# Sort, attention and second convolution of a graph-and-experts kernel: scatters moved, one-hots fused, close_conv reordered

## The chip, the core and the metric

The kernel runs on one core of a Trainium2 chip. The metric is device time in microseconds, from three runs of the kernel before: median 6406.24, lowest 6404.63, highest 6408.08.

## The reference

Four layers work on 6250 nodes of 256 features (padded to 49 tiles of 128) and 100,000 edges: a graph attention, a mixture of experts, a graph convolution pair with batch normalisation, and a routed mixture of experts. Each adds to `x` and takes a normalised `x`. Cut to what bears on the change:

```python
def reference(x, src, dst, ...):
    edge_index = jnp.stack([src, dst])
    x = x + _L0_gnn_ref(_layernorm(x), edge_index, W, a_l, a_r)      # attention, 4 heads of 64
    x = x + _L0_ffn_ref(_layernorm(x)[None], ...)[0]                 # experts, top 2 of 8
    x = x + _L1_gnn_ref(_layernorm(x), edge_index, W1, g1, b1, W2, g2, b2)
    x = x + _L1_ffn_ref(_layernorm(x)[None], ...)[0]                 # routed experts, gate_w, gate_b
    return x

def _L1_gnn_ref(x, es, W1, g1, b1, W2, g2, b2):
    ...
    def _gcn_conv(x, W, row, col, n_nodes):      # loops added; deg counted over col
        xl = x @ W.T
        dis = jnp.where(deg > 0, deg ** (-0.5), 0.0)
        msg = xl[row] * (dis[row] * dis[col])[:, None]
        return jax.ops.segment_sum(msg, col, num_segments=n_nodes)
    def _batchnorm(x, gamma, beta):
        m = jnp.mean(x, axis=0)
        v = jnp.mean((x - m) ** 2, axis=0)
        return (x - m) * jax.lax.rsqrt(v + EPS) * gamma + beta
    h = jax.nn.relu(_batchnorm(_gcn_conv(x, W1, ...), g1, b1))
    h = _batchnorm(_gcn_conv(h, W2, ...), g2, b2)
    return jax.nn.relu(h + x)
```

## The kernel before

The program is a row of stages, each a block of its own that ends when all engines have ended it: sort, project_heads, attend, close_attention, choose, experts0, conv1, conv_hidden, conv2, close_conv, route, dispatch, experts1, combine. Every engine has its own program; what orders them are semaphores.

**Edges.** The edges are held as 782 columns of 128. `sort` gives every edge a place in the order by source (for attend) and in the order by destination (for the convolutions). Its placement loop (L472 to L491, `factors`, a body for one column, unrolled by eight) builds one-hot matrices on DVE: per column `lo1` (128x128, the low part of the place, L478) and `hot` (128x880, L488), per four columns `dlo` and `dhi` (L484), which count degrees. ACT (`pay`, L543 and L544) multiplies `lo1` by two payloads, and PE (`place`, L654 and L656) adds the products up in PSUM. The order by destination is not made there: each column is sent by one indirect DMA of POOL (128 pairs of int32) to `slots_dst` in DRAM. These 782 scatters are dealt over the stages by constants: `EACH` = 14 per batch in 34 batches in the sort (476, L293), `MIDST` = 7 per group of seven tiles in project_heads (49, L828), `LASTS` = 7 per group in close_attention (49, L1288), and 208 in experts0 (L1530). In the two group stages POOL's queue holds, per group, the reciprocal root of the layer normalisation (`root`, L723, on which DVE's rescaling L703 waits) and then the seven scatters.

**attend** goes over the edges by source in 110 octets of eight columns. POOL gathers eight columns of rows per octet (`fetch`, L1035) into a ring of four octets; PE transposes them (L1065) and reduces, DVE makes one-hots (L1198) and softmax terms, ACT weighs rows (L1128, L1135), and copies the next addresses into `few` (`evict`, L1122).

**experts0**, per group: DVE adds the experts' outputs (L1641), normalises into `xn2`, makes `xs` = `xn2` times `dis` (L1661) and copies it to the accumulator of the convolution (L1665). SP stores `t_x` and then `xn2` when `normed2` says that `xs` is done.

**close_conv** takes the second convolution's sums, `c.acc`. Block 1: DVE scales them by `dis` (L1983), PE sums all rows by a matrix of ones (L1945), DVE subtracts the mean (L1992) and squares (L1994), PE sums the squares (L1956), and a few small steps make one factor per feature (`gam`). Block 2, per group of seven tiles, a loop:

```python
    do(dve.tensor_tensor(x3[:, s], view(g), wide(gam), ALU.mult), 1)
    do(dve.tensor_tensor(x3[:, s], x3[:, s], wide(bet), ALU.add), 2)
    do(dve.tensor_tensor(x3[:, s], x3[:, s], x[:, s], ALU.add), 3)
    do(dve.scalar_tensor_tensor(... scalar=0.0, in1=xr[:, s] ..., op0=ALU.max, op1=ALU.add), 4)
    normalise(dve, lnstep, rooted, g + 1, x3[:, s], xn[:, s], *ln, done=g * LN_STEPS)
    dve.sem_inc(normed, 1)
    dve.wait_ge(given, g + 1)
    dve.tensor_tensor(c.logit[...], psg[...], gb ..., ALU.add).then_inc(taken, 1)
```

`normalise` is statistics (L684 to L694), POOL's root (L723) and the rescaling (L703). SP loads `x` and `xr` two groups ahead, when `normed` frees their buffers, ACT stores `x3` and `xn` and evicts PE's transposes, PE makes the logits (L2091, L2098) after `normed`, and DVE waits for them (`given`) before it goes on.

## Time and profile before

| | |
|---|---|
| median of three runs | 6406.24 us |
| the profiled execution, its span | 6413.55 us, 6411.9 us |
| mean granted TensorE clock | 0.813 |
| PE, DVE, POOL, ACT busy | 4378.6, 3645.3, 3700.1, 2028.7 us |
| attend's gathers, L1035 | 880, 928.7 us busy |
| the convolutions' gathers, L947 | 1664, 1624.2 us busy |
| the sort's scatters, L293 | 476, 591.1 us busy |

The page's busy shares are means over stages with different limits, so none of them says what a change is worth. How to read it: find the stage of a changed line, look which wait ends last in a period of it, and follow the row's bracket, which gives the idle time of an engine just before the instruction and what ended it. The time of the stage's own period is the distance between the starts of the same line in two periods. POOL's spans are rough, and a matmul's end is modelled.

### The profile page before, as it was taken

How to read it: one execution, taken by the hardware profiler on the slowest of the kernel's cores; microseconds unless marked ns; L12 is line 12 of the kernel's file. 1: busy time of each engine (PE TensorE's matmuls, PEld its weight loads, DVE VectorE, ACT ScalarE, POOL GpSimd, SP SyncE). 2: the span in 40 equal slices, each digit the busy share in tenths (PEclk: the TensorE clock that was granted, in tenths of full speed). 3: DMA queues.
4: the chain of work that ended last, by engine and by line, in shares of the span. 5: the costliest groups of instructions: out<-in, count | busy, mean ns of one | idle time of the engine just before them, and what ended most of it. 6: DMA issues, size and time to landing. Idle time of an engine off the chain costs nothing. (4 is left out here: it accounts for less than half of the span.)

```text
span 6411.9 us, 96725 instructions
## 1 busy us (share of the span) xinstructions
PE 4378.6 (68%) x18795; PEld 2935.8 (46%) x18795; DVE 3645.3 (57%) x7985; ACT 2028.7 (32%) x6928; POOL 3700.1 (58%) x3574
## 2 busy tenths in 40 slices
PE   5799965878888874994555555775655555318990
PEld 2455534655665553663443344353434334315660
DVE  8799975888888875454444444224444444520005
ACT  1488852777777760220000000220000000002221
POOL 0677775777777746566777777007777775030004
PEclk9999987899889985997676776787677787559995
DMA  3000004444444464223333334103333334332113
GB/s 108 1 1 1 1 25 116 122 120 121 119 121 119 120 90 149 64 87 94 102 102 103 102 103 99 16 35 104 102 102 103 102 102 73 115 126 95 61 53 126
DMA packets 444765, 561.53 MB, mean 88 GB/s; under 512 B 198917, under 2 KB 340229, under 8 KB 444445
## 3 DMA queue, kind: packets, MB, share of 16 engines
q0 software_dynamic: 154144, 359.82, 21.4%
q1 hardware_dynamic: 258657, 168.89, 9.2%
q10 hardware_dynamic: 31900, 32.09, 1.5%
q8 instruction: 24, 0.39, 0.0%
q14 instruction: 40, 0.33, 0.0%
HBM read 467.78 MB, written 99.17 MB: 88 GB/s over the span
## 5 line engine op out<-in xcount | busy, mean ns | idle before, releaser
L947 POOL DMA_INDIRECT conv_sent<-t_x,conv_few x1664 | 1624.2, 976 | 654.4 <-issue 461.2
L1704 PE MATMUL conv_sum<-conv_sent,conv_oh 128*128 128x256 f32 x3328 | 1249.3, 541 | 959.3 <-DMA conv_sent<-t_x,conv_few 591.9
L1704 PEld LDWEIGHTS conv_sum<-conv_sent,conv_oh 128*128 128x128 f32 x3328 | 851.9, 268 | 1356.1 <-DVE acc_conv L1723 982.1
L1723 DVE TENSOR_TENSOR acc_conv<-acc_conv,conv_sum 128x256 f32 x1664 | 700.5, 421 | 1185.3 <-PE conv_sum L1704 805.6
L1035 POOL DMA_INDIRECT attend_rows<-t_h,attend_few x880 | 928.7, 1055 | 338.2 <-issue 267.3
L1135 ACT ACTIVATE attend_wr<-attend_rows,attend_wr 128x64 f32<-128x64 f32 x3520 | 863.3, 333 | 3.6
L961 ACT COPY conv_few<-idx_d 128x4 int32 (+1 forms) x416 | 80.5, 193 | 2075.4 <-DMA conv_sent<-t_x,conv_few 2075.4
L293 POOL DMA_INDIRECT slots_dst<-sort_few x476 | 591.1, 1242 | 167.6 <-issue 140.5
L1095 PE MATMUL attend_ps_sum<-attend_wr,attend_oh 128*128 128x260 f32 x1760 | 547.7, 440 | 105.8 <-DVE acc_heads L1241 105.8
L654 PE MATMUL sort_acc<-sort_masks,sort_l 128*128 128x440 f16 x3128 | 614.5, 348 | 6.2
L1166 DVE TENSOR_REDUCE attend_pmax<-attend_ps_max 128x4 f32<-128x1024 f32 x440 | 536.4, 1219 | 5.3 <-PE attend_ps_max L1072 2.8
L1095 PEld LDWEIGHTS attend_ps_sum<-attend_wr,attend_oh 128*128 128x128 f32 x1760 | 345.1, 218 | 183.7 <-ACT attend_wr L1135 118.1
L488 DVE TENSOR_SCALAR sort_masks<-iota,sort_ptile 128x880 f16<-128x880 f16 x782 | 382.8, 489 | 0.0
L1072 PE MATMUL attend_ps_max<-attend_keys,sel 128*128 128x256 bf16 x1760 | 307.3, 304 | 85.9 <-DVE attend_pmax L1166 46.7
L654 PEld LDWEIGHTS sort_acc<-sort_masks,sort_l 128*128 128x128 f16 x3128 | 248.2, 97 | 228.6 <-DVE sort_masks L488 21.8
L543 ACT ACTIVATE sort_l<-sort_lo,sort_pay 128x128 f16<-128x128 f16 x782 | 309.1, 395 | 128.7 <-DVE sort_lo L478 128.5
L2337 DVE TENSOR_TENSOR experts_y<-experts_ps_y,experts_b 128x256 f32<-128x256 f32 x64 | 27.1, 424 | 541.1 <-PE experts_ps_y L2301 541.1
L966 DVE TENSOR_TENSOR conv_oh<-iota,loc_d 128x512 f32<-128x512 f32 x416 | 285.6, 687 | 30.1 <-issue 19.2
L544 ACT ACTIVATE sort_l<-sort_lo,sort_pay 128x128 f16<-128x128 f16 x782 | 301.6, 386 | 0.0
L2350 POOL DMA_DIRECT2D slots_out<-experts_y x8 | 7.7, 960 | 483.9 <-DVEq L2340 483.9
L1072 PEld LDWEIGHTS attend_ps_max<-attend_keys,sel 128*128 128x128 bf16 x1760 | 181.0, 115 | 214.9 <-DVE attend_pmax L1166 140.7
L1530 POOL DMA_INDIRECT slots_dst<-experts_few x208 | 227.0, 1091 | 71.3 <-issue 58.5
(472 smaller groups left out, 6242.0 us busy)
## 6 DMA issues: line engine op xcount, KB each, us to landing
attend_line<-locals SPq DMA_DIRECT2D x110, 256.0 KB, 3.4
conv_sent<-t_x,conv_few POOLq DMA_INDIRECT x1664, 2.8
experts_w<-in_L_ffn_w_dram SPq DMA_DIRECT2D x16, 1024.0 KB, 9.9
attend_rows<-t_h,attend_few POOLq DMA_INDIRECT x880, 2.8
slots_in<-zeros SPq DMA_DIRECT2D x1, 8192.0 KB
experts_x<-slots_in SPq DMA_DIRECT2D x8, 1024.0 KB, 5.9
slots_dst<-sort_few POOLq DMA_INDIRECT x476, 2.1
slots_out<-experts_y POOLq DMA_DIRECT2D x8, 896.0 KB, 10.4
```

Source lines behind the costliest of these rows:

```text
L293: pool.indirect_dma_start(out=c.slots_dst[:, :], in_=few[:, s, k, 1:3], in_offset=None, out_offset=bass.IndirectOffsetOnAxis(ap=few[:, s, ...
L488: dve.tensor_scalar(hot[:, k, :], c.iota16[0:EP, :], ptile[:, bass.ds(t, 1)], None, ALU.is_equal).then_inc(onehot, 1)
L543: nc.scalar.activation(l12[:, k, 0, :], lo1[:, k, :], ACT.Copy, scale=pay1[:, bass.ds(t, 1)])
L654: pe.matmul(acc[:, a, 0:HALF], l12[:, k, m, :], hot[:, k, a * HALF:(a + 1) * HALF], start=False, stop=False)
L947: pool.indirect_dma_start(out=ring[:, QUAD * h + k, :], out_offset=None, in_=table[:, :], in_offset=bass.IndirectOffsetOnAxis(ap=few[:, h, ...
L1035: pool.indirect_dma_start(out=row[:, OCT * k + m, 0:TW], out_offset=None, in_=c.t_h[:, :], in_offset=bass.IndirectOffsetOnAxis(ap=few[:, k ...
L1072: last = pe.matmul(ps_max[:, j % 2, h // 2, (h % 2) * 2 * P:(h % 2) * 2 * P + 2 * P], c.sel[:, h, :], keys[:, k % 2, j * 2 * P:(j + 1) * 2 ...
L1095: last = pe.matmul(ps_sum[:, j % 2, 0:HEADS * W], oh[:, OCT * (k % 2) + m, :], wr[:, k % 2, m].rearrange("p h w -> p (h w)"), start=(m % 2 ...
L1135: last = nc.scalar.activation(wr[:, k % 2, m, h, 0:HD], row[:, OCT * k + m, h * HD:(h + 1) * HD], ACT.Copy, scale=wr[:, k % 2, m, h, HD:W])
L1166: dve.tensor_reduce(pmax[:, k % 2, :, 1 + j], ps_max[:, j % 2].rearrange("p b (h e) -> p (b h) e", h=2), AX.X, ALU.max).then_inc(reduced, 1)
L1704: pe.matmul(ps_sum[:, QUAD * (k % 2) + m, 0:D], oh[:, QUAD * k + m, :], sent[:, QUAD * k + m, :], start=True, stop=True).then_inc(scattere ...
L1723: dve.tensor_tensor(here, here, ps_sum[:, QUAD * (k % 2) + m, 0:D], ALU.add).then_inc(added, 1)
```

## The change

Five edits:

1. **Scatters dealt anew.** Sort 33 batches of 13 (429), project_heads 5 per group (35), attend 110, one behind the eight gathers of every octet, close_attention none, experts0 208 as before. In attend ACT copies the column's address and payload into `some` right behind the next gathers' addresses, after a wait for the scatter that used the slot before (`strewn`), and POOL waits for the copy (`listed`).
2. **Low-part one-hots of four columns** in one comparison of 128x512, with the four columns innermost (`each4` holds every lane number four times, `plo16` the places). ACT reads its column with a stride of four and waits once per four columns.
3. **Bias in the experts.** `L1_gnn_b2` is loaded in experts0 (`far`) and added to `xn2` behind the copy of `xs`, one 128x1792 addition per group; `xn2` is stored after it, `t_x` as before. Block 2 of close_conv loses the addition of `bet`.
4. **close_conv block 1.** The scaling goes: ACT writes `ones` times `dis` per tile (`widen`) and PE multiplies by that; DVE scales and subtracts in one operation per tile (`centre`), and ACT squares. SP issues the loads of block 2's first two groups.
5. **close_conv block 2**, unrolled over the groups and in place in `c.acc`: the combination of group g+1 ahead of the rescaling of group g, the logits of group g-1 behind the statistics of group g+1. SP's loads wait for `read`, after the combination.

On DVE in the sort, one block of four columns ahead of the loop (`sort_masks` is `hot`, `sort_plo` the low part). Before:

```order
L478 TENSOR_SCALAR sort_lo<-iota,sort_plo 128x128
L484 TENSOR_TENSOR sort_dlo<-iota,sort_dst_lo 128x512
L484 TENSOR_TENSOR sort_dhi<-iota,sort_dst_hi 128x196
L488 TENSOR_SCALAR sort_masks<-iota,sort_ptile 128x880
L478 TENSOR_SCALAR sort_lo<-iota,sort_plo 128x128
L488 TENSOR_SCALAR sort_masks<-iota,sort_ptile 128x880
L478 TENSOR_SCALAR sort_lo<-iota,sort_plo 128x128
L488 TENSOR_SCALAR sort_masks<-iota,sort_ptile 128x880
L478 TENSOR_SCALAR sort_lo<-iota,sort_plo 128x128
L488 TENSOR_SCALAR sort_masks<-iota,sort_ptile 128x880
```

and now (`sort_turn_at` holds `each4`, `sort_turn_lo` holds `plo16`):

```order
L476 COPY sort_turn_at<-iota 128x512
L484 TENSOR_TENSOR sort_lo<-sort_turn_at,sort_turn_lo 128x512
L488 TENSOR_TENSOR sort_dlo<-iota,sort_dst_lo 128x512
L488 TENSOR_TENSOR sort_dhi<-iota,sort_dst_hi 128x196
L492 TENSOR_SCALAR sort_masks<-iota,sort_ptile 128x880 x4
```

Ten operations become seven per four columns (the copy stands once ahead of all), and three two-input comparisons stand in a row.

On POOL in attend, the body of the loop of octets. Before:

```order
L1032 ISA
L1035 DMA attend_rows<-t_h,attend_few 128x266 x4
L1032 REGISTER_ALU
L1035 DMA attend_rows<-t_h,attend_few 128x266 x4
L1030 REGISTER_ALU
L1032 ISA
```

and now:

```order
L1039 ISA
L1042 DMA attend_rows<-t_h,attend_few 128x266 x4
L1039 REGISTER_ALU
L1042 DMA attend_rows<-t_h,attend_few 128x266 x4
L1047 DMA slots_dst<-attend_some 106672x2
L1037 REGISTER_ALU
```

One scatter stands behind every eight gathers.

On DVE in block 2 of close_conv, the last operations of a group and the first of the next. Before:

```order
L693 TENSOR_TENSOR closeconv_tmp<-closeconv_tmp,closeconv_st 128x7
L694 TENSOR_SCALAR closeconv_tmp<-closeconv_tmp 128x7
L703 TENSOR_SCALAR closeconv_xn<-closeconv_sq,closeconv_mean,closeconv_rstd 128x256 x7
L2056 TENSOR_TENSOR logit<-closeconv_ps_g,closeconv_gb 128x56
L2047 TENSOR_TENSOR closeconv_sq<-acc_conv,closeconv_gam 128x1792
L2048 TENSOR_TENSOR closeconv_sq<-closeconv_sq,closeconv_bet 128x1792
L2049 TENSOR_TENSOR closeconv_sq<-closeconv_sq,closeconv_x 128x1792
L2050 SCALAR_TENSOR_TENSOR closeconv_sq<-closeconv_sq,closeconv_xr 128x1792
L684 BN_STATS closeconv_st<-closeconv_sq 128x6 x7
```

and now:

```order
L699 TENSOR_SCALAR closeconv_tmp<-closeconv_tmp 128x7
L2081 TENSOR_TENSOR logit<-closeconv_ps_g,closeconv_gb 128x56
L2072 TENSOR_TENSOR acc_conv<-acc_conv,closeconv_gam 128x1792
L2074 TENSOR_TENSOR acc_conv<-acc_conv,closeconv_x 128x1792
L2075 SCALAR_TENSOR_TENSOR acc_conv<-acc_conv,closeconv_xr 128x1792
L708 TENSOR_SCALAR closeconv_xn<-acc_conv,closeconv_mean,closeconv_rstd 128x256 x7
L689 BN_STATS closeconv_st<-acc_conv 128x6 x7
```

The rescaling (L703, now L708) has moved behind the next group's three operations, and the logits that follow the statistics are those of the group before.

The diff, cut to its core:

```diff
-MIDST, LASTS = 7, 7
-EACH = 14
+MIDST, WITHIN = 5, 110
+EACH = 13
...
+        plo16 = turn_lo[:, :].bitcast(F16)[:, 0:EC + QUAD]
+        each4 = turn_at[:, :].bitcast(F16)[:, 0:P * QUAD].rearrange("p (v q) -> p v q", q=QUAD)
-        lo1 = sb("lo1", [EP, U, P], F16)
+        lo1 = sb("lo1", [EP, U // QUAD, P, QUAD], F16)
...
             def factors(t, k, turn):
                 dve.wait_ge(spread, t + 1)
-                dve.tensor_scalar(lo1[:, k, :], c.iota16[0:EP, 0:P], plo[:, bass.ds(t, 1)], None, ALU.is_equal
-                                  ).then_inc(place_ready, 1)
                 if k % QUAD == 0:
                     dve.wait_ge(spread, t + QUAD)
                     many = min(QUAD, EC - t) if isinstance(t, int) else QUAD
+                    dve.tensor_tensor(lo1[:, k // QUAD, :, 0:many], each4[:, :, 0:many],
+                                      plo16[:, bass.ds(t, many)].unsqueeze(1).broadcast_to([EP, P, many]), ALU.is_equal
+                                      ).then_inc(place_ready, 1)
...
             def pay(t, k, turn):
-                act.wait_ge(place_ready, t + 1)
+                if k % QUAD == 0:
+                    act.wait_ge(place_ready, (U // QUAD) * turn + k // QUAD + 1)
                 act.wait_ge(spread, t + 1)
-                nc.scalar.activation(l12[:, k, 0, :], lo1[:, k, :], ACT.Copy, scale=pay1[:, bass.ds(t, 1)])
+                nc.scalar.activation(l12[:, k, 0, :], lo1[:, k // QUAD, :, k % QUAD], ACT.Copy, scale=pay1[:, bass.ds(t, 1)])
...
                                                 ).then_inc(gathered[2 * k + h], 16)
+                pool.wait_ge(listed, ROWS * turn + k + 1)
+                pool.sem_inc(passed, 1)
+                pool.indirect_dma_start(out=c.slots_dst[:, :], in_=some[:, k, 1:3], in_offset=None,
+                                        out_offset=bass.IndirectOffsetOnAxis(ap=some[:, k, 0:1], axis=0)
+                                        ).then_inc(strewn[k], 16)
...
+                    at = FIRST * EACH + MIDST * GROUPS + ROWS * turn + k + ROWS
+                    act.wait_ge(strewn[k], 16 * turn + 16)
+                    nc.scalar.copy(some[:, k, :], c.trio[:, :, bass.ds(at, 1)].rearrange("p w a -> p (w a)")
+                                   ).then_inc(listed, 1)
...
-            def body(g, s, j):
-                root(pool, c, lnstep, rooted, passed, g, ln[2], ln[3])
...
-                for n in range(LASTS):
-                    pool.indirect_dma_start(out=c.slots_dst[:, :], in_=few[:, s, n, 1:3], in_offset=None,
...
+            groups(pool, lambda g, s, j: root(pool, c, lnstep, rooted, passed, g, ln[2], ln[3]))
...
-                sp.wait_ge(normed2, g + 1)
+                sp.wait_ge(normed2, 2 * g + 1)
                 sp.dma_start(rows(c.t_x, g, D), xs[:, :, :]).then_inc(stored2, 16)
+                sp.wait_ge(normed2, 2 * g + 2)
                 sp.dma_start(rows(c.xn2, g, D), xn2[:, :, :]).then_inc(stored2, 16)
...
+                dve.tensor_tensor(xn2[:, :, :], xn2[:, :, :], wide(far), ALU.add).then_inc(step2, 1)
...
+                for g in range(2):
+                    sp.dma_start(xr[:, g], rows(c.x2, g, D)).then_inc(xin[g], 16)
+                    sp.dma_start(x[:, g], rows(c.xn2, g, D)).then_inc(xin[g], 16)
...
-                        pe.matmul(ps_m[:, 0:D], c.ones[:, :], c.acc[:, bass.ds((g * UNROLL + k) * D, D)], start=False,
-                                  stop=False)
+                        t = g * UNROLL + k
+                        pe.wait_ge(widened, t + 1)
+                        pe.matmul(ps_m[:, 0:D], factor[:, k, :], c.acc[:, bass.ds(t * D, D)], start=False, stop=False
+                                  ).then_inc(summed, 1)
...
+                        nc.scalar.activation(factor[:, k, :], c.ones[:, :], ACT.Copy, scale=c.dis[:, bass.ds(t, 1)]
+                                             ).then_inc(widened, 1)
...
+                    nc.scalar.activation(sq[:, s].rearrange("p k d -> p (k d)"),
+                                         c.acc[:, bass.ds(g * (UNROLL * D), UNROLL * D)], ACT.Square).then_inc(squared, 1)
...
-                    dve.tensor_tensor(view(g), view(g), dis, ALU.mult).then_inc(scaled, 1)
...
+                        last = dve.scalar_tensor_tensor(out=at, in0=at, scalar=c.dis[:, bass.ds(t, 1)], in1=mean[:, :],
+                                                        op0=ALU.mult, op1=ALU.subtract)
...
-                    dve.tensor_tensor(view(g), view(g), wide, ALU.subtract).then_inc(done2, 1)
-                    dve.wait_ge(done2, g + 1)
-                    dve.tensor_tensor(sq[:, s], view(g), view(g), ALU.mult).then_inc(squared, 1)
...
+            combine_rows(0)
+            statistics(dve, lnstep, view(0), ln[0], ln[1], ln[3], 0)
+            for g in range(GROUPS):
+                s = g % 2
+                if g + 1 < GROUPS:
+                    combine_rows(g + 1)
+                if g >= 2:
+                    dve.wait_ge(stored[s], 32 * (g // 2))
+                    dve.wait_ge(turned, g * UNROLL + UNROLL)
+                rescale(dve, lnstep, rooted, g + 1, view(g), xn[:, s], ln[1], ln[2], g * LN_STEPS)
                 dve.sem_inc(normed, 1)
-                dve.wait_ge(given, g + 1)
+                if g + 1 < GROUPS:
+                    statistics(dve, lnstep, view(g + 1), ln[0], ln[1], ln[3], (g + 1) * LN_STEPS)
+                if g >= 1:
+                    logits(g - 1)
+            logits(GROUPS - 1)
```

## Rows read from the trace of the kernel before

**Rows 1.** Page, costliest groups (busy us, mean ns; idle us before, its releaser).
```profile
L1035 POOL DMA_INDIRECT attend_rows<-t_h,attend_few x880 | 928.7, 1055 | 338.2 <-issue 267.3
```

**Rows 2.** One line's instructions, L293 (duration ns minimum/median/maximum, first and last start us).
```profile
L293 POOL DMA_INDIRECT slots_dst<-sort_few x476: 952/964/7225, 190.4 to 961.2; - x159
```

**Rows 3.** The same view, L478.
```profile
L478 DVE TENSOR_SCALAR sort_lo<-iota,sort_plo x782: 233/241/459, 277.8 to 900.9; 128x128 f16<-128x128 f16 x196
```

**Rows 4.** One line's waits, L654: for whom PE sat idle (us, times).
```profile
  DVE sort_masks L488: 21.8, 67
```

**Rows 5.** Timeline, sort's placement loop (start us, length us, engine; idle before).
```profile
301.94 0.68 DVE L484 TENSOR_TENSOR sort_dlo<-iota,sort_dst_lo 128x512 f16<-128x512 f16 x1
301.98 1.47 POOL L293 DMA_INDIRECT slots_dst<-sort_few  x1 [0.30 <-issue]
...
302.54 0.35 DVE L484 TENSOR_TENSOR sort_dhi<-iota,sort_dst_hi 128x196 f16<-128x196 f16 x1
...
303.17 0.27 DVE L478 TENSOR_SCALAR sort_lo<-iota,sort_plo 128x128 f16<-128x128 f16 x1
...
303.33 0.43 DVE L488 TENSOR_SCALAR sort_masks<-iota,sort_ptile 128x880 f16<-128x880 f16 x1
```

**Rows 6.** Timeline, the sort's end.
```profile
932.12 1.43 SPq L271 DMA_DIRECT2D locals<-sort_masks  x1
...
961.21 0.96 POOL L293 DMA_INDIRECT slots_dst<-sort_few  x1 [0.30 <-issue]
...
968.51 0.06 DVE L742 MEMSET heads_five<- 128x1 f32 x1 [36.79 <-PEq L204]
```

**Rows 7.** One line's landing times, L271.
```profile
DMA to landing us min/median/max: 10.3/10.3/10.3
```

**Rows 8.** One line's waiters and what they waited for, L703.
```profile
  POOL heads_rstd L723: 21.0, 7
...
  POOL close_rstd L723: 10.6, 5
```

**Rows 9.** One line, L1035 (as rows 2), and one of its waits.
```profile
L1035 POOL DMA_INDIRECT attend_rows<-t_h,attend_few x880: 940/946/1935, 1084.9 to 2349.6; - x176
...
  ACT attend_wr L1135: 69.6, 73
```

**Rows 10.** The same view, L1065.
```profile
L1065 PE MATMUL attend_ps_key<-ident,attend_rows x880: 219/219/314, 1095.1 to 2365.1; 128*28 128x128 bf16 x176
```

**Rows 11.** Timeline, attend.
```profile
1705.66 1.22 DVE L1198 TENSOR_TENSOR attend_oh<-iota,loc_s 128x1024 f32<-128x1024 f32 x1
1705.89 1.81 POOL L1035 DMA_INDIRECT attend_rows<-t_h,attend_few  x1 [0.31 <-issue]
```

**Rows 12.** All waits from 1200 to 2300 us (us, times, longest).
```profile
ACT attend_wr L1128 <- DVE attend_sc L1213: 224.4, 95, 2.6
```

**Rows 13.** Timeline, the end of experts0.
```profile
2943.30 1.09 DVE L1665 COPY acc_conv<-experts_xs 128x1792 f32<-128x1792 f32 x1 [0.25 <-DVE experts_xs L1661]
```

**Rows 14.** One line's waits, L1641.
```profile
  PE experts_ps_y L1576: 156.1, 49
```

**Rows 15.** Timeline, DVE, first group of close_conv's second block.
```profile
5490.83 2.02 DVE L2047 TENSOR_TENSOR closeconv_sq<-acc_conv,closeconv_gam 128x1792 f32<-128x1792 f32 x1 [8.91 <-DMA closeconv_x<-xn]
...
5504.78 2.35 DVE L703 TENSOR_SCALAR closeconv_xn<-closeconv_sq,closeconv_mean,closeconv_rstd 128x256 f32<-128x256 f32 x7 [1.70 <-POOL closeconv_rstd L723]
5516.93 0.22 DVE L2056 TENSOR_TENSOR logit<-closeconv_ps_g,closeconv_gb 128x56 f32 x1 [9.80 <-PE closeconv_ps_g L2098]
```

**Rows 16.** One line, L2056 (as rows 2).
```profile
L2056 DVE TENSOR_TENSOR logit<-closeconv_ps_g,closeconv_gb x7: 216/217/217, 5516.9 to 5675.8; 128x56 f32 x6, 128x56 f32<-128x56 f32 x1
```

**Rows 17.** Line groups, 5416 to 5445 and 5440 to 5480 us (columns: rows 1).
```profile
L1945 PE MATMUL closeconv_ps_m<-acc_conv,ones 128*128 (+1 forms) x98 | 24.1, 413 | 1.8 <-DVE acc_conv L1983 1.8
...
L1956 PE MATMUL closeconv_ps_v<-closeconv_sq,ones 128*128 128x256 f32 x96 | 23.9, 405 | 8.6 <-DVE closeconv_sq L1994 8.6
```

**Rows 18.** DMA view, 5480 to 5680 us: GB/s in 40 equal slices.
```profile
GB/s 38 354 340 4 0 46 383 305 0 0 2 309 385 38 0 0 159 380 196 0 0 53 382 298 0 0 1 292 385 56 0 0 253 116 0 0 0 166 205 2
```

More of the change, by code:

```diff
@@ L1914, in close_conv @@
     (loaded, scaled, meaned, squared, used, varied, step, rooted, lnstep, passed, normed, turned, xt_made, given,
-     taken, done2) = (sem(s) for s in ("loaded scaled meaned squared used varied step rooted lnstep passed normed "
-                                       "turned xt_made given taken done2").split())
+     taken) = (sem(s) for s in ("loaded scaled meaned squared used varied step rooted lnstep passed normed "
+                                "turned xt_made given taken").split())
     xin, stored = [sem("xin0"), sem("xin1")], [sem("stored0"), sem("stored1")]
+    widened, summed, read = sem("widened"), sem("summed"), sem("read")
     with ExitStack() as ctx:
@@ L1967, in _, with widen, square @@
                 pool.tensor_tensor(vcol[:, 2:4], vcol[:, 0:2], c.neghalf[:, 0:2], ALU.pow).then_inc(rooted, 1)
+            @block.scalar
+            def _(act):
+                act.sem_inc(summed, UNROLL)
+                def widen(g, s, j):
+                    for k in range(UNROLL):
+                        t = g * UNROLL + k
+                        act.wait_ge(summed, t + 1)
+                        nc.scalar.activation(factor[:, k, :], c.ones[:, :], ACT.Copy, scale=c.dis[:, bass.ds(t, 1)]
+                                             ).then_inc(widened, 1)
+                groups(act, widen)
+                def square(g, s, j):
+                    act.wait_ge(scaled, g + 1)
+                    act.wait_ge(used, g + 1)
+                    nc.scalar.activation(sq[:, s].rearrange("p k d -> p (k d)"),
+                                         c.acc[:, bass.ds(g * (UNROLL * D), UNROLL * D)], ACT.Square).then_inc(squared, 1)
+                groups(act, square)
             @block.vector
@@ L2059, in _, with do, combine_rows @@
-            groups(dve, body)
+            n = [base]
+            def do(ins):
+                ins.then_inc(step, 1)
+                n[0] += 1
+                dve.wait_ge(step, n[0])
+            def combine_rows(g):
+                s = g % 2
+                do(dve.tensor_tensor(view(g), view(g), wide(gam), ALU.mult))
+                dve.wait_ge(xin[s], 32 * (g // 2) + 32)
+                do(dve.tensor_tensor(view(g), view(g), x[:, s], ALU.add))
+                do(dve.scalar_tensor_tensor(out=flat(view(g)), in0=flat(view(g)), scalar=0.0, in1=flat(xr[:, s]),
+                                            op0=ALU.max, op1=ALU.add))
+                dve.sem_inc(read, 1)
@@ L2082, in _ @@
             pe.sem_inc(turned, 14)
-            def body(g, s, j):
-                pe.wait_ge(normed, g + 3)
+            for g in range(GROUPS):
+                s = g % 2
+                pe.wait_ge(normed, g + 1)
+                if g >= 2:
+                    pe.wait_ge(taken, g - 1)
                 for k in range(UNROLL + 1):
```

136 lines of the change are left out of this document (57 added, 79 removed).

## The prediction

> **What bounds the kernel now.** I read the page's list of costliest groups first, then, stage by stage, the waits of the lines that the change touches and the timeline of one period. No engine bounds the whole span, so each part is priced in its own stage.
>
> The columns that the change redistributes are 782 identical scatters on POOL, one column each. The sort sends 476 of them between 190.4 and 961.2, 1.62 us apart [rows 2]; undisturbed, one takes 0.96 with 0.30 ahead of it [rows 6], so 1.26. In the sort's placement loop (782 columns, first one-hot at 277.8, last at 900.9 [rows 3]: 623.1 us, 3.19 per four columns) PE waits 21.8 us in all for DVE's masks [rows 4]; without those waits it would need 601.3, 3.08 per four columns. DVE is therefore the bound by 3%, with PE right behind it. After the loop the stage's end is POOL's: SP has issued the last table by 932.12 + 1.43 [rows 6], which lands 10.3 later [rows 7], at about 943, but scatters go on to 962.2, and project_heads begins at 968.5, after 36.79 us of idle DVE [rows 6].
>
> In project_heads and close_attention DVE waits 21.0 and 10.6 us for POOL's reciprocal roots, which stand in POOL's queue behind seven scatters [rows 8]. In attend the 880 gathers are 928.7 us busy and 338.2 idle [rows 1]: 1266.9 over 110 octets is 11.52 us an octet. Only 69.6 of the idle time is a wait for ACT [rows 9], so POOL has hardly any slack there, and there the change puts 110 scatters. In close_conv's second block (seven groups) every step of a group waits for the one before: DVE is idle 1.70 us for the root, then 9.80 for PE's logits [rows 15], and the first and the last group's logits start at 5516.9 and 5675.8 [rows 16], so a group takes 26.5 us.
>
> **The change part by part.**
>
> *Sort, loop.* Per four columns four one-hots go and one 128x512 compare comes. One old one-hot holds DVE 0.16 us (303.17 to 303.33); the compare of that size which is already there holds it 0.60 (301.94 to 302.54) [rows 5]. DVE's block would then be at most 3.19 - 0.64 + 0.60 = 3.15. Priced as the smaller neighbour, 128x196 at 0.35, it would be 2.90, under PE's 3.08. By the first I save (3.19 - 3.15) x 195.5 = 8 us, by the second the whole wait of PE, 21. The new compare reads the columns' indices four in a row along its innermost axis, where the old one repeats one value, so I lean to the cheap row: **-18**, with 0 and -21 as the ends. The Trainium skill (VectorE: DVE Perf Modes, What auto-detection actually checks) says that a two-input operation runs at double rate if all its tensors are 16-bit with unit step, which the new compare meets and the old one does not; by it the loop becomes PE's and saves 21, by the row of 0.60 it saves 8. ACT now waits once for four columns, and PE's order is the same.
>
> *Sort, tail.* 47 scatters fewer at 1.26 to 1.62 are 59 to 76 us, so POOL would be done at 886 to 903, long before SP. The end is then SP's: 932.12 + 1.43 - 18 + 10.3 = 925.9, and the next stage starts as far behind it as it lagged behind POOL (961.21 + 0.96 to 968.51, 6.3): 932.2, against 968.5. Sort in all: **-36**, between -18 and -40.
>
> *project_heads.* Two scatters fewer per group are 2.5 us, of which DVE can use its wait less the root itself (1.70 [rows 15]): 21.0 - 7 x 1.70 = 9.1. The last group ends behind PE and gains nothing: **-7**, -3 to -9.
>
> *attend.* One scatter per octet: 0.96 + 0.33 (338.2 - 69.6 over the other 807 gaps) = 1.29. It can use up the wait for ACT beyond an ordinary gap, 69.6 - 73 x 0.33 = 45.5, 0.41 an octet. So POOL's octet becomes 11.52 - 0.41 + 1.29 = 12.40, 0.88 more, 97 us over 110. Ahead of that stands a queue: the last gather starts at 2349.6 [rows 9], and PE transposes its rows only at 2365.1 [rows 10]. Of these 15.5 us I take 9 for rows lying ready (an estimate), which are spent before anyone waits. **+88**. Uncertain is a hold: the gather issued inside DVE's 1.22 us compare took 1.81 instead of the usual 0.95 [rows 11], and a mean of 1055 ns [rows 1] against a median of 946 [rows 9] is 0.87 an octet, about one such hold. When POOL sets the pace the two fall otherwise: from no hold (cost near 0) to 1.2 us of it (+125). I keep the trace's 0.87. ACT's new copy, and its wait for the scatter of the same slot, stand behind the copy that releases the next gathers; ACT waits for DVE in nearly every octet, 224.4 us in 95 of them [rows 12], which covers an estimated 0.2 us a copy. Uncovered it is 110 x 0.2 = 22.
>
> *close_attention.* The same waits go: 10.6 less one root of 1.70 for the last group, which nothing covers: **-9**, -5 to -11.
>
> *experts0.* One 128x1792 addition per group on DVE, 2.02 with a gap of 0.04. DVE waits for PE's output 156.1 us over the 49 tiles [rows 14], 3.2 a tile, so six groups cover it. Behind the last group nothing does: the store of the features, so far released ahead of the 1.09 us copy at 2943.30 [rows 13], now waits for that copy and the addition, 3.2 us; with one more small load at the stage's start **+3.5**, +2 to +5. Uncovered in all groups it is 14.
>
> *close_conv, block 1.* The scaling leaves DVE; ACT writes the scaled ones and PE multiplies by them. PE's 98 passes, 24.1 us, follow 1.8 us of waiting for DVE, and in the square pass PE waits 8.6 for it [rows 17]. Of the 8.6 two operations of 2.02, 4.0, are the first group's and stay. The rest goes, since DVE's centrings (seven 256-column operations, 0.29 each by their share of 2.02, and their starts) and ACT's square, an estimated 2, both lie under PE's 3.5 a group (14 of 96 passes in 23.9 us). **-5**; if ACT starts slowly or gives PE less than a tile per 0.49, +3; at best -8.
>
> *close_conv, block 2.* DVE's own work per group is 5490.83 to 5504.78 + 2.35 = 5507.13, less the wait of 1.70: 14.60. Without the bias, 2.06, and with the logits, 0.22 + 0.10, it is 12.86 [rows 15]. In the new order the next group's combination lies between a group's statistics and its rescaling, so the root is covered, and the logits are taken one group later, 17 us after PE could begin; PE needs 9.8 of the 12.9. Seven groups are 90.0, and the end has one bare root and one bare PE pass: 90.0 + 1.70 + 9.80 = 101.5. The first group no longer waits 8.91 for its load [rows 15], which is issued a block earlier: start at about 5482.7, end at 5584.2 against 5676.0. **-91**, -75 to -95. The loads and stores of a group, 4 x 0.92 = 3.67 MB, have to fit into 12.9 us; in the trace these four run together at 380 to 385 GB/s [rows 18], so they need 9.6.
>
> Sum: -36 - 7 + 88 - 9 + 3.5 - 5 - 91 = -56.5. The profiled execution took 6413.55, 7.3 above the median of the three runs, 6406.24: 6357 against the first, **6350** against the second.
>
> **The rivals.**
>
> *Scatters held in the sort* (slower). The scatter issued at 301.98, just behind the start of the compares, took 1.47 [rows 5]: it ended 0.56 after them (302.54 + 0.35). The new compare lengthens this stretch from 0.95 to 1.3 to 1.55 us of every 3.08. Two scatters per four columns still fit: one is released 0.56 behind the stretch, the next starts 0.30 later, so 0.9 us of free time are enough and 1.5 are there. If the hold reaches further, or the stretch beyond 2.2, only one fits. Then 601 us of loop take 195 scatters; of the 429 some 54 were sent before it, 180 are left, 227 us at 1.26, and the stage ends some 144 later than before instead of 36 sooner: 6350 + 180 = 6530. The kernel is slower from about 2.0 us a scatter on. The Trainium skill (SBUF — State Buffer, Who interferes with whom) speaks for this: a VectorE operation with two SBUF inputs and a GpSimd instruction that reads SBUF contend for a port, which the first to come holds as an exclusive lock for its whole length; the old one-hots have one tensor input, the new compare has two. The held scatter agrees with it. Chance 0.08.
>
> *attend at the hold's other ends.* Half of the hold gone: +40, 6302; chance 0.15 for that and better. A longer hold, or the copies uncovered: +125, 6387; chance 0.09.
>
> *Block 2 bound by its transfers.* If the four took 16 us a group, six groups lose 3.1 each: 6369. Against it stands the rate above. Chance 0.05.
>
> *The compare relieves nothing.* If DVE's block stays at 3.19, the loop keeps its time and the sort gains only its tail: 6368. Chance 0.06.
>
> **How the numbers follow.** The forecast as summed has 0.57. The attend term moves it by 45 either way, the others together by 20: 6295 to 6400 leaves out the held sort and the cheapest attend, under 0.2. A measurement of this kernel can tell 0.2%, 13 us, from no change. Only several dear ends together come within that, 0.06; the slower side is the held sort and such sums: faster 0.84, within 0.06, slower 0.10.
>
> **What would show it.** In the sort: PE's waits for the masks near zero, the loop at 600 to 608 us, the last scatter ahead of SP's last issue, DVE idle about 18 us instead of 36.79 before project_heads. In attend: the octet at 12.4, and POOL without waits for ACT. In block 2: groups 12.9 apart, DVE without waits for PE or DMA. I am wrong if the octet stays at 11.5, if a scatter in the sort's loop rises above 2 us, or if block 2 waits on its loads.

## The result, and the profile after

The changed kernel takes 6316.5 us (median of four runs, 6314.5 to 6319.5), the kernel before 6407.2 on the same chip: a ratio of 0.9857, with a 95% interval of 0.984 to 0.9874. The profiled execution spans 6317.8 us, against 6411.9. Stage by stage, from the first instruction of one stage to the first of the next:

| stage | before | after | difference | forecast |
|---|---|---|---|---|
| sort | 968.4 | 923.7 | -44.7 | -36 |
| project_heads | 113.3 | 107.6 | -5.7 | -7 |
| attend | 1315.8 | 1378.1 | +62.3 | +88 |
| close_attention | 107.9 | 93.0 | -14.9 | -9 |
| choose | 12.5 | 12.5 | 0 | 0 |
| experts0 | 432.6 | 442.1 | +9.6 | +3.5 |
| conv1 to conv2 | 2466.5 | 2463.1 | -3.3 | 0 |
| close_conv | 259.6 | 162.2 | -97.5 | -96 |
| the rest | 735.4 | 735.6 | +0.2 | 0 |
| sum | 6411.9 | 6317.8 | -94.1 | -56.5 |

Sort, one line's instructions (duration ns minimum/median/maximum, first and last start, what ended the idle time before). It answers to [rows 3]:

```profile
L484 DVE TENSOR_TENSOR sort_lo<-sort_turn_at,sort_turn_lo x196: 294/425/430, 278.5 to 880.4; 128x512 f16<-128x512 f16 x195, 128x256 f16<-128x256 f16 x1
...
  PE sort_psd L661: 63.5, 194
```

The loop went from 623.1 us to 601.9 by this line and L478 (by the 782 `sort_masks`, which are the same in both, from 622.3 to 601.8), DVE now waits for PE in nearly every block, and the compare takes 0.43 us, not 0.60. The sort's scatters, against [rows 2], and the timeline of the stage's end, SP's and DVE's, against [rows 6], and the landing time of L273's table, against [rows 7]:

```profile
L295 POOL DMA_INDIRECT slots_dst<-sort_few x429: 954/1067/3049, 190.5 to 859.4; - x143
```

```profile
913.64 1.43 SPq L273 DMA_DIRECT2D locals<-sort_masks  x1
923.74 0.39 SPq L807 DMA_DIRECT2D heads_w<-in_L_gnn_W_dram  x1
...
923.81 0.06 DVE L747 MEMSET heads_five<- 128x1 f32 x1 [10.55 <-PEq L204]
```

```profile
DMA to landing us min/median/max: 9.7/9.7/9.7
```

POOL is done at 861, long before SP. The bracket's PEq L204 is the end of the stage, which all engines reach together: it comes 0.4 us behind the landing of SP's last table (913.64 + 9.7 = 923.3). DVE idles 10.55 us for that, instead of 36.79 for POOL. In attend, POOL's two groups (busy us, mean ns, idle before) against [rows 1, 9], and PE's wait for the gathered rows (us, times, longest), after and then before:

```profile
L1042 POOL DMA_INDIRECT attend_rows<-t_h,attend_few x880 | 905.7, 1029 | 270.0 <-issue 242.6 <-ACT attend_wr L1155 26.1 <-ACT attend_few L1129 1.3
L1047 POOL DMA_INDIRECT slots_dst<-attend_some x110 | 123.1, 1119 | 33.5 <-issue 32.6 <-ACT attend_wr L1155 0.9
```

```profile
PE attend_ps_key L1079 <- DMA attend_rows<-t_h,attend_few: 129.1, 64, 4.7
PE attend_ps_key L1065 <- DMA attend_rows<-t_h,attend_few: 8.4, 4, 6.5
```

The two groups sum to 1332 us, which is all the time from the first gather to the last scatter: POOL rests no longer than the bare gap between two issues, its waits for ACT fell from 69.6 to 26.1 (83 of 0.31, ordinary gaps), and PE waits for rows, 129.1 us instead of 8.4. The octet went from 11.52 to 12.11 by these rows. The stage's first and last gather and transpose, after, against [rows 9, 10]:

```profile
L1042 POOL DMA_INDIRECT attend_rows<-t_h,attend_few x880: 942/946/1997, 1034.4 to 2362.6; - x176
L1079 PE MATMUL attend_ps_key<-ident,attend_rows x880: 219/219/314, 1044.7 to 2380.2; 128*28 128x128 bf16 x176
```

In close_conv's second block, DVE's timeline of one group (start us, length us) against [rows 15]:

```profile
5502.52 2.03 DVE L2072 TENSOR_TENSOR acc_conv<-acc_conv,closeconv_gam 128x1792 f32<-128x1792 f32 x1
5504.58 2.03 DVE L2074 TENSOR_TENSOR acc_conv<-acc_conv,closeconv_x 128x1792 f32<-128x1792 f32 x1
5506.65 2.02 DVE L2075 SCALAR_TENSOR_TENSOR acc_conv<-acc_conv,closeconv_xr 128x1792 f32<-128x1792 f32 x1
5508.83 2.35 DVE L708 TENSOR_SCALAR closeconv_xn<-acc_conv,closeconv_mean,closeconv_rstd 128x256 f32<-128x256 f32 x7 [0.16 <-DVE acc_conv L2075]
5511.33 2.39 DVE L689 BATCH_NORM_STATS2 closeconv_st<-acc_conv 128x6 f32<-128x256 f32 x7 [0.15 <-DVE closeconv_xn L708]
...
5515.39 0.22 DVE L2081 TENSOR_TENSOR logit<-closeconv_ps_g,closeconv_gb 128x56 f32<-128x56 f32 x1
5515.52 2.02 DVE L2072 TENSOR_TENSOR acc_conv<-acc_conv,closeconv_gam 128x1792 f32<-128x1792 f32 x1
```

A group takes 13.00 us instead of 26.5, and no bracket of it names POOL, PE or a DMA. In the experts, PE's hidden-layer matmuls in the whole stage, after and then before:

```profile
L1574 PE MATMUL experts_ps_h<-experts_xt,experts_w 128*128 128x448 f32 x448 | 180.5, 566 | 3.7 <-ACT experts_xt L1597 3.7
L1568 PE MATMUL experts_ps_h<-experts_xt,experts_w 128*128 128x448 f32 x448 | 172.8, 547 | 3.7 <-ACT experts_xt L1591 3.7
```

The windows around the first boundary between two groups, after (columns: window, length, busy us and instructions of PE, PEld, DVE, ACT, POOL; then the granted clock, DMA share, GB/s), with half a microsecond of the third by itself, and then before:

```profile
2588.00:2592.00 4.00, 4.00 (x21) 3.46 (x20) 0.42 (x1) 0.00 (x0) 3.06 (x4) 1.00 0.02 1
2592.00:2596.00 4.00, 2.84 (x16) 1.71 (x15) 3.65 (x6) 2.33 (x7) 3.30 (x2) 0.97 0.01 1
2596.00:2600.00 4.00, 4.00 (x7) 1.73 (x6) 2.55 (x12) 0.63 (x1) 0.99 (x1) 0.60 0.01 0
2600.00:2604.00 4.00, 4.00 (x12) 2.09 (x11) 3.40 (x8) 1.67 (x3) 0.53 (x1) 1.00 0.00 0
...
2597.00:2597.50 0.50, 0.50 (x2) 0.34 (x1) 0.43 (x3) 0.00 (x0) 0.00 (x0) 0.50 0.00 0
```

```profile
2595.00:2599.00 4.00, 2.84 (x14) 1.58 (x14) 3.82 (x8) 2.18 (x7) 2.76 (x2) 1.00 0.01 1
2599.00:2603.00 4.00, 4.00 (x12) 2.01 (x11) 2.02 (x11) 1.39 (x3) 1.52 (x1) 1.00 0.00 0
```

PE does much the same in both, transposes with gaps (2.84 of 4 us busy) and then matmuls. After, the granted clock falls to its lower level (0.50, 1.2 GHz) for some 3.4 us just behind the transposes, and 7 matmuls get through where 12 did; before, it stays at 2.4 GHz.

### The profile page after: what moved, and what is told of

Its sections match the earlier page's. It is cut to its first block and busy times, and to the rows that moved or that the text cites. A ratio compares the mean times of both kernels' runs of the same rounds, so it can differ in the third digit from the quotient of the medians.

```text
span 6317.8 us, 95301 instructions
## 1 busy us (share of the span) xinstructions
PE 4409.6 (70%) x18795; PEld 2981.3 (47%) x18795; DVE 3549.3 (56%) x7428; ACT 2071.8 (33%) x7096; POOL 3665.2 (58%) x3566
## 5 line engine op out<-in xcount | busy, mean ns | idle before, releaser
L1042 POOL DMA_INDIRECT attend_rows<-t_h,attend_few x880 | 905.7, 1029 | 270.0 <-issue 242.6
L295 POOL DMA_INDIRECT slots_dst<-sort_few x429 | 513.7, 1197 | 147.0 <-issue 120.7
L1109 PE MATMUL attend_ps_sum<-attend_wr,attend_oh 128*128 128x260 f32 x1760 | 568.1, 453 | 41.4 <-DVE acc_heads L1261 39.5
L1086 PE MATMUL attend_ps_max<-attend_keys,sel 128*128 128x256 bf16 x1760 | 324.6, 317 | 58.1 <-DVE attend_pmax L1186 36.3
L548 ACT ACTIVATE sort_l<-sort_lo,sort_pay 128x128 f16<-128x128 f16 x782 | 314.3, 402 | 117.3 <-DVE sort_lo L484 114.2
L549 ACT ACTIVATE sort_l<-sort_lo,sort_pay 128x128 f16<-128x128 f16 x782 | 309.9, 396 | 0.0
L492 DVE TENSOR_SCALAR sort_masks<-iota,sort_ptile 128x880 f16<-128x880 f16 x782 | 301.8, 447 | 0.0
```

Source lines behind the costliest of these rows:

```text
L295: pool.indirect_dma_start(out=c.slots_dst[:, :], in_=few[:, s, k, 1:3], in_offset=None, out_offset=bass.IndirectOffsetOnAxis(ap=few[:, s, ...
L548: nc.scalar.activation(l12[:, k, 0, :], lo1[:, k // QUAD, :, k % QUAD], ACT.Copy, scale=pay1[:, bass.ds(t, 1)])
L549: nc.scalar.activation(l12[:, k, 1, :], lo1[:, k // QUAD, :, k % QUAD], ACT.Copy, scale=pay2[:, bass.ds(t, 1)]).then_inc(paid, 1)
L1042: pool.indirect_dma_start(out=row[:, OCT * k + m, 0:TW], out_offset=None, in_=c.t_h[:, :], in_offset=bass.IndirectOffsetOnAxis(ap=few[:, k ...
L1086: last = pe.matmul(ps_max[:, j % 2, h // 2, (h % 2) * 2 * P:(h % 2) * 2 * P + 2 * P], c.sel[:, h, :], keys[:, k % 2, j * 2 * P:(j + 1) * 2 ...
L1109: last = pe.matmul(ps_sum[:, j % 2, 0:HEADS * W], oh[:, OCT * (k % 2) + m, :], wr[:, k % 2, m].rearrange("p h w -> p (h w)"), start=(m % 2 ...
```

## The experiments

All stage lengths in us, of the profiled execution, scatters in brackets. e4 is the kernel before with the new dealing; e1 to e3, e8 and e9 are the changed kernel with its scatters dealt otherwise, e5 to e7 and e10 the changed kernel with one edit. Where a run's edit touches more lines than are shown, `...` stands for them.

```
                sort         heads       attend        close      experts0     close_conv  span
before          968.4 (476)  113.3 (49)  1315.8 (0)    107.9 (49)  432.6 (208)   259.6    6411.9
after           923.7 (429)  107.6 (35)  1378.1 (110)   93.0 (0)   442.1 (208)   162.2    6317.8
e4_deal_only    937.3 (429)  105.8 (35)  1378.9 (110)   94.2 (0)   432.3 (208)   259.5    6423.2
e2_deal_old     948.8 (476)  110.5 (49)  1320.6 (0)    107.6 (49)  435.0 (208)   163.0    6296.8
e1_none         935.5 (468)  107.1 (42)  1320.3 (0)     94.2 (0)   516.5 (272)   162.0    6349.1
e3_half         936.8 (468)  107.4 (35)  1321.2 (55)    92.9 (0)   456.8 (224)   162.0    6289.3
e8_even_octets  936.5 (468)  111.0 (49)  1329.2 (57)    93.1 (0)   437.7 (208)   161.9    6281.9
e9_spread       924.3 (455)  107.4 (42)  1320.8 (56)    95.2 (21)  437.8 (208)   159.8    6253.7
e5_logits_same  922.8 (429)  107.1 (35)  1384.9 (110)   93.1 (0)   437.0 (208)   192.1    6353.7
e6_bias_back    924.4 (429)  108.0 (35)  1382.0 (110)   93.0 (0)   431.5 (208)   175.7    6331.6
e7_lo_plain     923.6 (429)  107.1 (35)  1378.1 (110)   94.3 (0)   436.9 (208)   161.6    6314.2
e10_between     925.1 (429)  107.7 (35)  1367.7 (110)   93.1 (0)   439.5 (208)   161.9    6309.9
```

**Theory:** the one-hots and close_conv are the gain, the new dealing of the scatters is a loss, and it is one because of attend. **Rival:** the dealing pays, since it frees the sort's tail.

**The dealing alone**, put into the kernel before:

```diff
-MIDST, LASTS = 7, 7
-EACH = 14
+MIDST, WITHIN = 5, 110
+EACH = 13
...
```

> The kernel before with the new dealing alone. Theory: attend +62, close_attention -15, project_heads -6, the sort's end goes from POOL to SP's last table, 932.1 + 10.3 = 942.4 instead of 968.5, -26; in all +15 on 6407: 6422. The placement loop stays at 623 us. Rival (the new dealing pays by itself): under 6400.

6424.8 us in one run, against 6411.5 before (median of seven, the highest 6415.6): slower by 13, as expected. The sort gains 31, attend loses 63. One thing was not as expected: the placement loop took 617 us, not 623, so 5 of the sort's gain come from the loop, without a new one-hot.

**The changed kernel with the old dealing:**

```diff
-MIDST, WITHIN = 5, 110
-EACH = 13
+MIDST, LASTS = 7, 7
+EACH = 14
...
```

> The changed kernel with the scatters dealt as before (476 in the sort, 49 in project_heads, 49 in close_attention, none in attend). Theory: attend -62, close_attention +15 (10 of waits for the root, 5 of the last scatter's landing), project_heads +6, sort +7 (last scatter about 923, next stage at 930); total 6316.5 - 34 = 6282. Rival (moving the scatters was worth the time it was moved for): 6316 or more.

6298.9 us (ratio 0.9829, 0.9813 to 0.9846), some 18 below the changed kernel, though the two intervals just touch. The sign is the theory's, the size was half: attend gains 58, but POOL's 476 scatters end the sort again, 25 us later, and close_attention is 15 longer. Of the 21 us between the two profiled spans 7 are experts0, where only the changed kernel's execution shows the lower clock (e5 and e7, dealt like it, do not).

**No scatter in attend:**

```diff
-MIDST, WITHIN = 5, 110
-BATCH = 13
+MIDST, WITHIN = 6, 0
+BATCH = 17
...
```

> The changed kernel without scatters in attend: 36 batches of 13 in the sort (468), 6 per group in project_heads (42), none in attend and close_attention, batches of 17 in experts0 (272). Theory (the scatters in attend cost POOL's queue, and the rest of the change does not need them there): attend falls from 1377.6 us back to 1315, the sort stays at 923.7 since POOL's last scatter comes at about 913, project_heads +3, experts0 as it is since POOL idles in it; in all 6316.5 - 59 = 6258. Rival (the sort's early end needs the scatters gone): project_heads starts at 945 or later, and the total is 6280 or more. Rival (the roots in experts0 get late behind 17 scatters): experts0 longer by 5 us or more.

6348.3 us (0.9901, 0.9884 to 0.9917): a miss by 90. Attend was freed as expected (1320.3), but the sort ended 12 us later (its last scatter ended at 927, not 913), and the 64 scatters that went to the experts cost 74 us there, as the second rival had it. Line groups of PE and DVE in that stage of this run:

```profile
L1567 PE MATMUL experts_ps_y<-experts_w,experts_hid 128*128 128x256 f32 x784 | 186.1, 401 | 61.0 <-DVEq L1634 55.9 <-ACT experts_hid L1588 5.1
...
L708 DVE TENSOR_SCALAR experts_yo<-experts_y,experts_mean,experts_rstd 128x256 f32<-128x256 f32 x49 | 16.5, 411 | 89.4 <-POOL experts_rstd L728 89.4
```

The roots stand behind 34 scatters a group instead of 26; DVE waits 89.4 us for them (10.8 in the changed kernel) and PE 55.9 for DVE. I had treated the experts as a place with room; 26 per group fill it, for the 28 of the next run cost some 20 us there already.

**A scatter behind every second octet:**

```diff
-BATCH = 13
+BATCH = 14
...
-MIDST, WITHIN = 5, 110
+MIDST, WITHIN = 5, 55
...
+                if k % 2:
+                    return
                 pool.wait_ge(listed, ...)
...
```

> The changed kernel with a scatter behind every second octet only (55), 468 in the sort, 35 in project_heads, 224 in experts0. Theory (POOL has 0.66 us to spare per octet, a scatter takes 1.26): two octets of POOL take 2 x 10.86 + 1.26 = 22.98 against 23.04 of what follows, so attend takes 1315 to 1325, almost nothing for 55 scatters. Rival (each scatter costs the same, 62.3 / 110 = 0.57): attend 1346.

6291.0 us in one run. Attend takes 1321.2, the same as with none and not the rival's 1346; the whole gains less, since the experts with 14 a batch take 456.8. POOL in attend, with 55 scatters, and then with none (e2_deal_old):

```profile
L1042 POOL DMA_INDIRECT attend_rows<-t_h,attend_few x880 | 914.7, 1039 | 287.1 <-issue 238.4 <-ACT attend_wr L1161 47.5 <-ACT attend_few L1131 1.3
L1049 POOL DMA_INDIRECT slots_dst<-attend_some x55 | 54.9, 998 | 16.8 <-issue 14.9 <-ACT attend_wr L1161 1.8
```

```profile
L1040 POOL DMA_INDIRECT attend_rows<-t_h,attend_few x880 | 930.4, 1057 | 340.9 <-issue 265.4 <-ACT attend_wr L1140 74.2 <-ACT attend_few L1120 1.3
```

55 scatters cost 71.7 us of POOL; its idle time ahead of the gathers gave 53.8 and shorter gathers 15.7. The price is not linear: nothing for 55, 57 to 64 us for 110 (1378 to 1385 in the five profiles with this attend).

**The scatter between the two halves of the gathers:**

```diff
                     for m in range(QUAD * h, QUAD * h + QUAD):
                         pool.indirect_dma_start(out=row[...], ...)
-                pool.wait_ge(listed, ROWS * turn + k + 1)
-                ...
+                    if h == 0:
+                        pool.wait_ge(listed, ROWS * turn + k + 1)
+                        ...
```

> One edit to the changed kernel: in attend the scatter stands between the two halves of an octet's gathers instead of behind them. Theory (with a scatter behind every octet POOL's own work, nine descriptors at about 1.26 and some 0.9 us of holding, is the octet): 12.1 us an octet again, attend 1378 to 1385. Rival (the price comes from where the scatter stands, since it delays the next octet's first gathers): the octet falls towards 11.8 or below, attend 1350 or less. Its experts, whose code is that of the changed kernel, are one more look at the six group boundaries: about 436 us if the clock does not fall there.

6311.6 us in one run; attend 1367.7, ten below the expected band and far above the rival's 1350. POOL's scatters there:

```profile
L1048 POOL DMA_INDIRECT slots_dst<-attend_some x110 | 110.7, 1006 | 33.5 <-issue 31.4 <-ACT attend_wr L1156 1.8 <-ACT attend_some L1143 0.3
```

The first 100 octets are 12.02 apart, against 12.10: the scatters' mean fell from 1119 to 1006 ns, and the gathers' rose from 1029 to 1035. So the place changes a little how long the instructions take, and what lies behind the octets gave the other microsecond or two.

**The low parts in the layout of the other compares:**

```diff
-dve.tensor_tensor(lo1[:, k // QUAD, :, 0:many], each4[:, :, 0:many],
-                  plo16[:, bass.ds(t, many)].unsqueeze(1).broadcast_to([EP, P, many]), ALU.is_equal)
+dve.tensor_tensor(lo1[:, k:k + many, :], c.iota16[0:EP, 0:P].unsqueeze(1).broadcast_to([EP, many, P]),
+                  plo16[:, bass.ds(t, many)].unsqueeze(2).broadcast_to([EP, many, P]), ALU.is_equal)
...
```

> One edit to the changed kernel: the four-column compare of the low parts in the sort writes the layout of the other one-hots (the column outermost, its one index repeated along the innermost axis) instead of four indices side by side along the innermost axis. Theory (the compare is cheap, 0.425 us, because of that layout): it takes 0.60 to 0.68, as the other compare of 128x512 does, DVE's block of four columns grows by 0.18 to 0.25 to about 3.0, TensorE's waits for masks come back, and the sort gets 0 to 14 us longer than 923.7. Rival (the gain is the number of instructions, four to one, whatever their layout): 0.42 us again, and the sort stays at 923.7.

6315.9 us in one run, and half of each. The compare's line:

```profile
L484 DVE TENSOR_TENSOR sort_lo<-iota,sort_turn_lo x196: 425/692/766, 278.4 to 880.3; 128x512 f16<-128x512 f16 x195, 128x256 f16<-128x256 f16 x1
...
  PE sort_psd L662: 2.0, 1
```

The layout does set the duration (692 ns, not 425), as the theory has it. But it eats only most of DVE's 63.5 us of waiting, and the loop keeps its 601.9 us: going from four instructions to one was enough to make PE the bound, if barely (DVE idles 8.7 of the 580 us from 300 to 880, against 59.1).

**The logits one group earlier:**

```diff
-                if g >= 1:
-                    logits(g - 1)
-            logits(GROUPS - 1)
+                logits(g)
```

> One edit to the changed kernel: in close_conv's second block the logits of group g are taken right behind the statistics of group g+1, instead of one group later. Theory (the gain of that block comes from the logits standing a group later, so that TensorE's pass, 8.5 to 9.8 us from the rescaled rows to the last logit, is covered): DVE has only the statistics, some 4.3 us, to cover it, so it waits about 5.5 us in six groups; close_conv 162.2 -> 195, and the whole about 33 us over the changed kernel. Rival (the early loads and the covered root bring the gain, and the place of the logits is free): close_conv stays at 162 to 165. In experts0, whose code is unchanged, a second profile also tells whether the falls of the granted clock at the six group boundaries (TensorE hidden-layer matmuls 566 ns mean instead of 541) belong to that code (442 us again) or to the execution (about 434).

6355.4 us in one run; close_conv 192.1, +30. DVE's logits in that run, and in the changed kernel:

```profile
L2081 DVE TENSOR_TENSOR logit<-closeconv_ps_g,closeconv_gb 128x56 f32<-128x56 f32 x7 | 1.5, 216 | 40.8 <-PE closeconv_ps_g L2137 40.8
```

```profile
L2081 DVE TENSOR_TENSOR logit<-closeconv_ps_g,closeconv_gb 128x56 f32<-128x56 f32 x7 | 1.5, 217 | 9.7 <-PE closeconv_ps_g L2139 9.5
```

So the place of the logits is worth 30 of the 97.5 us that close_conv gained; DVE's wait for PE shows the same 31.

**The bias back in close_conv**, out of the experts:

```diff
                 do(dve.tensor_tensor(view(g), view(g), wide(gam), ALU.mult))
+                do(dve.tensor_tensor(view(g), view(g), wide(bet), ALU.add))
...
```

> One edit to the changed kernel: the bias is added in close_conv's second block again (7 additions of 2.03 us each) and no longer in the experts. Theory: in that block DVE is the bound and every operation counts, so close_conv goes from 162.2 to 176.6 (+14.4); in the experts the addition lies in DVE's wait for TensorE, and only the last group's addition is bare, so experts0 gets 0.5 to 2 us shorter if the clock falls there again, about 8 to 10 if it does not. The whole: +4 to +14 us over the changed kernel. Rival (the addition is what stretched the experts by 9.6 us): experts0 goes to 432 to 433, and would do so in every profile without the addition and in none with it.

6333.2 us in one run: close_conv 175.7 (+13.5, seven additions of 2), experts0 431.5. In the five kernels with 13 a batch and the addition whose clock does not fall between groups (e2, e5, e7, e8, e9) experts0 takes 435.0 to 437.8, without the addition (before, e4, e6) 431.5 to 432.6. PE's last output lies 42.5 to 42.7 us ahead of the next stage in the five, 38.0 to 38.2 in the three: the addition costs 4 to 5 us.

**Dealt by these rooms:** 57 scatters in attend, none beyond 26 a group in the experts.

```diff
-MIDST, WITHIN = 5, 110
+MIDST, WITHIN = 7, 57
...
+                early = isinstance(o, int) and o < ROWS
+                if k % 2 and not early:
+                    return
...
```

`early` stands for the first four octets.

> A version put together from the stages as they were measured: the changed kernel with 468 scatters in the sort (13 per four columns, 36 times), 7 per group in project_heads, 57 in attend (behind the first four octets and then every second one), none in close_attention, 13 per batch in the experts. Theory (POOL has about 0.66 us to spare per octet of attend, so a scatter of 1.26 to 1.30 is free behind every second octet and costs 0.6 behind every one): sort 936.8, heads 110.5, attend 1321 to 1323, close_attention 93, experts0 435 to 442, the rest as in the changed kernel: 6270 to 6279. Rival (every scatter in attend costs its 0.5 us, free places or not): attend 1350, the whole about 6300.

6285.7 us (0.9812, 0.9796 to 0.9829), 7 above the upper end. Attend took 1329.2 instead of 1322: its first 100 octets are 11.51 apart as wanted, but the rows of the last two octets were transposed 28 to 29 us after their gathers were issued, 15 to 20 in the eleven other profiles. POOL was done in time: from its last gather to the next stage it is 56.4 us, 46.8 in the next run.

**And once more**, with 13 of the sort's and seven of project_heads' scatters moved:

```diff
-MIDST, WITHIN = 7, 57
+MIDST, WITHIN, LASTS = 6, 56, 3
...
```

> The version of e8_even_octets dealt once more: 455 scatters in the sort instead of 468, 6 per group in project_heads instead of 7, 56 in attend (the first three octets and then every second one), 3 per group in close_attention instead of none, 13 per batch in the experts as before. Theory (each stage has room for a number of scatters on POOL and charges nothing up to it): in e8 POOL's last scatter of the sort ended at 928.5 and the stage at 936.5; 13 fewer at 1.26 end at 912 and land by 920, so SP's last table ends the sort again, at 923.7 (-12.8); project_heads 110.5 -> 107 (-3.5); close_attention 93 -> 93 to 96, since three scatters take 3.8 us of a group of 13; attend 1321 to 1329. The whole: 13 to 16 us below e8, about 6264 to 6273. Rival (a scatter costs its 0.3 us wherever it stands): the 20 moved ones give nothing back, 6286.

6261.0 us (0.9771, 0.9754 to 0.9787), 55 below the changed kernel, the best of all and 3 below the theory's range. The dealt stages came out as the theory priced them: sort 924.3 (SP's end again), project_heads 107.4, attend 1320.8, close_attention 95.2 with 21 scatters in it.

## Why the prediction was right, and where it was not

The kernel became faster by 91 us where 56 were forecast; 6316.5 lies within 6295 to 6400. By its own steps:

*Sort, loop: -20 to -21, forecast -18.* The cheap row was the right one, and PE waits for no mask any more. The dealing alone gives 5 of them (e4), the one-hots alone all of them (e2, 601.8). The working behind the dear row was too dear, though: it gave 3.15 us a block, so that little would be gained, while e7_lo_plain, with 0.69 us a compare, stays under PE's 3.08. I had taken an old one-hot for 0.16 us, the distance of two starts; DVE's idle time shows the blocks at (601.9 - 63.5) / 195 = 2.76 in the changed kernel and at about 3.04 in e7_lo_plain, so without the compare a block is 2.34 to 2.35, and the four old ones weighed (3.19 - 2.35) / 4 = 0.21 each. The Trainium skill (VectorE: DVE Perf Modes, What auto-detection actually checks) was borne out in direction: two compares of one size took 425 and 692 ns by their operands' innermost step, 1.6 times and not twice.

*Sort, tail: the step that failed is the lag behind SP.* I added 1.43 for the issue and a lag of 6.3, taken from the end behind POOL. The landing counts from the issue's start, and the next stage begins 0.4 behind it: 913.64 + 9.7 + 0.4 = 923.74, where I had 932.2. That is 8 us. *Held scatters:* the last one started at 859.4. In the loop the scatters are 1.54 us apart, less than the 1.60 before, where the rival needed 2.0. The lock of which the Trainium skill tells (SBUF — State Buffer, Who interferes with whom) decided nothing here.

*project_heads: -5.7 for -7.* DVE's seven waits for the root are 12.3 us, from 21.0.

*attend: the mechanism was right (POOL becomes the bound), its terms were mis-sized.* The octet grew by 0.59, not 0.88. The step that failed is the waiting that a scatter can use up: I allowed 0.41 an octet, counting only waits put down to ACT beyond a gap of 0.33, and measured is (338.2 - 270.0) / 110 = 0.62, since a bare gap is 0.30. The hold, which I kept at 0.87 an octet, shrank: the gathers' mean fell from 1055 to 1029 ns, 0.21 an octet, which the scatter's own longer mean (1.12 and 0.30, for 1.29) takes back in part: 1.42 - 0.62 - 0.21 = 0.59. And of the queue of 9 us that I took off hardly anything was returned: 110 x 0.59 = 65, measured 62.3. The lag from an octet's last gather to its last transpose did fall in mid-stage by the 9 that I had estimated, from 12 us to 3, but in the last four octets it is 14 to 18 in the changed kernel and 13 to 20 before, and for the very last 17.6 (2362.6 to 2380.2) and 15.5. The two errors have opposite signs (32 too dear, 6 too cheap); what is left, 26, is most of the whole miss, 38 between the profiled executions.

*close_attention: -14.9 for -9.* The waits for the root went from 10.6 to 1.8 as forecast. Left out was the stage's end, which waited for POOL's last seven scatters: DVE idles 1.9 us there instead of 6.9, 5 less.

*experts0: +9.6 for +3.5.* Five of the seven groups took 54.64 us instead of 52.94 because of the lower clock, 8.5 us; the first output came 0.5 later, and the end 0.6. With the slower PE the addition was covered, as I had priced it. Where the clock holds it is not: it costs 4 to 5, since DVE's group then takes 53.6 us in the mean against PE's 52.94, so that it falls 3 further behind PE by the sixth group, and the last group adds the rest. The addition does not by itself make the clock fall: e2, e5, e7, e8 and e9 run the same code at 2.4 GHz at every boundary between groups.

*close_conv: -97.5 for -96.* Block 1 gained 6.6 (centrings of 0.48 each, not 0.29, still under PE's pace), block 2 ran at 13.0 to 13.1 a group, DVE never waited there for a load, and e5 and e6 give two parts: 30 by the logits' place, 14 by the bias. The other 47 of block 2 (the covered root, the early loads, the new order of the combination) have no run of their own.

*Conv1 to conv2: -3.3.* Nothing changed there; over all twelve profiles that stretch lies between 2461 and 2468, so I take it for the spread of executions.

What the prediction could not show is how the sum came about: the dealing as a whole is a loss of some 13 us (e4; e2 gives 18 by the medians, and 14 by the spans without experts0), hidden under the gain of the rest.

## What to carry to other kernels

Room on an engine is a number of instructions per period, free up to it and near full price beyond (the second 55 scatters in attend cost 1.0 us each, the 16 and the 64 more in the experts 1.2): find for each stage the work that the engine can take before it becomes the bound, and fill every stage to there and no further (455, 42, 56, 21 and 208 were worth 55 us against 429, 35, 110, 0 and 208). Idle time that can be used up is the whole idle time less the bare gaps, not only what is put down to one releaser. A step that leaves a wait behind it (a root behind scatters) is priced where that wait is, not where the step stands.

## What the runs showed of the hardware that I had not expected

- The granted clock can fall to 1.2 GHz for 3.4 us behind each group's transposes in one execution and not in another of the same code: in the changed kernel at five boundaries, in e10_between at the last four (1.70 us a group each time), in e2, e5, e7, e8 and e9 at none. PE's work up to the fall is much the same. What decides it stays open.
- At the end of attend gathers land late in every kernel: from 100 to 60 us ahead of the next stage the 16 DMA engines are busy 95% of the time or more for 83 to 98 GB/s, where 39 to 54% gave 102 to 126 from 200 to 140 us ahead. In e8_even_octets the last rows were transposed 28 to 29 us after their gathers were issued. This was not followed up.
